# A decoder block in split float32: order of the last attention slots, and the first weight quarter in float32

## The edit

Last slots. On TensorE the transposes of the third norm move from slot b + 60, after the output product, to slot b + 61, ahead of it; the fifth stays behind the output product of slot 64. On ScalarE the copy of the attention's transposed probabilities comes first, then the copy of the norm's transposes and the next norm (both ahead of the exponentials); the stacking copies move behind the exponentials. On VectorE the second part of the last rotary tile moves behind the masking. On GpSimd the inverse root (power) of the third norm moves behind the slot's scaling of probabilities and behind the stacking of slots 62 and 63. Start. The first of four quarters of the weight product reads the float32 chunks as they are loaded, one float32 matmul for three split ones; its two chunks are neither rounded nor subtracted, the loads that reuse their buffers wait for this product, and eight idle matmuls run instead of nine.

```diff
@@ sync: load_chunk
+                elif c >= CH_A + RAW:
+                    sp.wait_ge(wlo, c - CH_A - RAW + 1)
                 elif c >= CH_A:
-                    sp.wait_ge(wlo, c - CH_A + 1)
+                    sp.wait_ge(raw_prod, 1)
@@ tensor
-            for i in range(9):
+            for i in range(8):
                 pe.matmul(ps[:, 7, 0:P], idle[:], idle[:], start=True, stop=True)
+            def raw_product():
+                pe.wait_ge(in_stg[0], 16)
+                pe.wait_ge(in_stg[1], 16)
+                for m in range(KC):
+                    mm = pe.matmul(ps[:, m, :], stg[:, 0, m * P:(m + 1) * P], stg[:, 1, :], start=True,
+                                   stop=False)
+                mm.then_inc(raw_prod, 1)
...
-            for k in range(KC - 1):
+            raw_product()
+            for k in range(RAW // 2, KC - 1):
                 weight_product(k)
@@ tensor: slot
+                if TAIL + 3 <= n <= SLOTS:
+                    transpose_c(n - TAIL - 3)
                 if n >= 2:
...
-                if TAIL + 2 <= n <= SLOTS:
-                    transpose_c(n - TAIL - 2)
+                if n == SLOTS:
+                    transpose_c(4)
@@ scalar: slot
-                if TAIL + 3 <= n <= SLOTS:
-                    split_c(n - TAIL - 3)
                 if n == TAIL + 2:
                     norm_c(0)
                 if 1 <= n <= SLOTS:
                     split_p(n - 1, turn)
-                if TAIL + 3 <= n < TAIL + 6:
-                    stack_hi(n - TAIL - 2)
+                if TAIL + 3 <= n <= SLOTS:
+                    split_c(n - TAIL - 3)
+                    norm_c(n - TAIL - 2)
                 if n == SLOTS:
-                    norm_c(B - 4)
                     for i in range(3):
                         down_hi(i)
...
-                if n == TAIL + 2:
-                    stack_hi(0)
-                if TAIL + 2 <= n <= SLOTS and n != SLOTS - 1:
-                    norm_c(n - TAIL - 1)
+                if TAIL + 2 <= n < TAIL + 6:
+                    stack_hi(n - TAIL - 2)
+                if n == SLOTS:
+                    norm_c(B - 3)
@@ vector: slot
-                if n == TAIL + 1:
-                    rope(2 * KV * TE - 1, turn, (1,))
...
                 if n == TAIL + 1:
-                    rope(2 * KV * TE - 1, turn, (2,))
+                    rope(2 * KV * TE - 1, turn, (1, 2))
@@ gpsimd: tail
             for n in tail_slots:
-                if n >= TAIL + 2:
-                    inverse(2, n - TAIL - 1)
                 slot(n)
-                if n == TAIL + 1:
-                    inverse(2, 0)
-                    gate_up_lo(0, 1)
...
                 if n == TAIL + 4:
                     pool.wait_ge(normd, n + 1)
                     stack_lo(bg_s, bg_raw, bs_hi, 2, bg_lod)
                 if n == TAIL + 5:
                     pool.wait_ge(normd, n + 1)
                     stack_lo(bu_s, bu_raw, bs_hi, 4, bu_lod)
+                if n >= TAIL + 1:
+                    inverse(2, n - TAIL - 1)
+                if n == TAIL + 1:
+                    gate_up_lo(0, 1)
...
```

More of the change, by code:

```diff
@@ L40 @@
 CH_A, CH_CTX = 8, 8
+RAW = 2
 CH0 = CH_A + CH_CTX
@@ L230, in decoder_block @@
         chunk_hi, chunk_lo, wlo = sem("chunk_hi"), sem("chunk_lo"), sem("wlo")
+        raw_prod = sem("raw_prod")
         agg, vepd, powd = sem("agg"), sem("vepd"), sem("powd")
@@ L468, in _ @@
             pe.wait_ge(idle_set, 1)
-            for i in range(9):
+            for i in range(8):
                 pe.matmul(ps[:, 7, 0:P], idle[:], idle[:], start=True, stop=True)
+            def raw_product():
[5 more added lines that the diff above has]
+                mm.then_inc(raw_prod, 1)
             def weight_product(k):
-                pe.wait_ge(chunk_hi, 2 * k + 2)
-                pe.wait_ge(wlo, 2 * k + 2)
+                pe.wait_ge(chunk_hi, 2 * k + 2 - RAW)
+                pe.wait_ge(wlo, 2 * k + 2 - RAW)
                 for m in range(KC):
@@ L752, in chunk @@
                 if c == CH_A:
-                    act.wait_ge(wlo, CH_A)
+                    act.wait_ge(wlo, CH_A - RAW)
                 if c >= CH0:
@@ L771, in load_table @@
                                function)
-            for c in range(CH_A - 2):
+            for c in range(RAW, CH_A - 2):
                 chunk(c)
@@ L1109, in weight_lo @@
             def weight_lo(c):
-                dve.wait_ge(chunk_hi, c + 1)
+                dve.wait_ge(chunk_hi, c + 1 - RAW)
                 hi, lo = chunk_dst(c)
@@ L1408, in chunk @@
             def chunk(c, turn=None):
-                pool.wait_ge(chunk_hi, at(c + 1, CPT, turn))
+                pool.wait_ge(chunk_hi, at(c + 1 - RAW, CPT, turn))
                 hi, lo = chunk_dst(c)
@@ L1544, in _ @@
                     stack_lo(bu_s, bu_raw, bs_hi, 4, bu_lod)
+                if n >= TAIL + 1:
+                    inverse(2, n - TAIL - 1)
+                if n == TAIL + 1:
+                    gate_up_lo(0, 1)
+                if n == TAIL + 2:
+                    gate_up_lo(1, 0)
+                if n == TAIL + 3:
+                    gate_up_lo(1, 1)
             inverse(2, B - 1)
```

## The computation

```python
# x, ctx: 8 x 128 x 512 float32
attn = (w1 @ w2.T) * sparse_mask                     # 512 x 512
x = x + gelu(layernorm(x) @ attn + b2)
q, k, v = layernorm(x) @ wq, ctx @ wk, ctx @ wv      # 32 query heads, 8 key heads of 128, rotary on q and k
x = x + softmax(q @ k.T / sqrt(128) + mask) @ v @ wo
g = silu(lin(layernorm(x), w1q, a1, b1)) * lin(layernorm(x), w3q, a3, b3)
x = x + lin(g, w2q, a2, b2)      # lin: x @ tile(w, (1, 4)).T + 0.5 * x @ A.T @ B.T
```

## Where the time went without the edit

| what | value |
|---|---|
| median time | 707.75 us |
| profiled execution | 709.52 us, span in the trace 707.7 us |
| TensorE busy | 700.2 us (99%) |
| VectorE, ScalarE, GpSimd busy | 482.8, 320.9, 353.3 us (68%, 45%, 50%) |
| chain that ended last | PE 93%, DVE 3%, POOL 2%, ACT 1% |
| DMA share in the first 16 us | 0.88 of 16 engines |

### One profiled run, no edit

How to read it: one execution, slowest core, us unless ns; L and a number is a source line. 1 busy time by engine, 2 the same in 40 slices (tenths; PEclk the granted TensorE clock), 3 DMA queues, 4 the chain that set the end, 5 groups by cost and what they waited for, 6 DMA issues and landing times.

```text
span 707.7 us, 11825 instructions
## 1 busy us (share of the span) xinstructions
PE 700.2 (99%) x3634; PEld 585.0 (83%) x3634; DVE 482.8 (68%) x1294; ACT 320.9 (45%) x941; POOL 353.3 (50%) x304
## 2 busy tenths in 40 slices
PE   9999999999999999999999999999999999999998
PEld 7788888888888888888888888888888888866775
DVE  5978676566666665666657656676656668769966
ACT  5875534443433343434344434343434346865432
POOL 1599743363654442636443425364524345648543
PEclk9999999999999999999999999999999999999999
DMA  8433311011211010102110101111101015000011
GB/s 303 141 90 104 90 31 31 16 45 30 75 45 31 18 31 26 45 30 60 45 45 16 30 30 45 30 45 45 61 16 31 1 41 164 0 1 1 0 60 60
DMA packets 19775, 35.51 MB, mean 50 GB/s; under 512 B 2651, under 2 KB 3931, under 8 KB 19731
## 3 DMA queue, kind: packets, MB, share of 16 engines
q1 hardware_dynamic: 19731, 35.01, 16.2%
HBM read 32.91 MB, written 2.10 MB: 49 GB/s over the span
## 4 chain that ended last, share of the span: by engine, by line
PE 93%; DVE 3%; POOL 2%; ACT 1%; issue 1%; DMA 0%; DVEq 0%; SPq 0%; ACTq 0%
PE ps L263 26%; PE ps L265 26%; PE ps L264 26%; PE ps L583 7%; PE ps L594 4%; PE ps L660 2%; PE ps L636 1%; POOL xres L1426 1%; POOL rstd L1420 1%; PE ps L570 1%; DVE o_l L1234 1%; ACT pr L950 0%; PE ps L489 0%; DVE xT_l L1089 0%; DMA stg<-in_stream 0%
## 5 line engine op out<-in xcount | busy, mean ns | idle before, releaser
L1491 POOL TENSOR_TENSOR pr<-pr,rc 128x512 f32<-128x512 f32 x64 | 66.7, 1042 | 277.3 <-DVE rc L1274 277.3
L897 ACT CAST pT_h<-ps 128x512 fp32r<-128x512 f32 x64 | 37.6, 587 | 241.0 <-PE ps L594 241.0
L1222 DVE TENSOR_TENSOR pT_l<-ps,pT_h 128x512 fp32r<-128x512 f32 x64 | 44.3, 692 | 101.1 <-ACT pT_h L897 101.1
L263 PE MATMUL ps<-wo_h,o_h 128*128 128x512 f32 x256 | 106.0, 414 | 1.5 <-DVE o_l L1234 1.2
L1431 POOL TENSOR_TENSOR qr<-qr,rot 128x512 f32<-128x512 f32 x80 | 102.5, 1289 | 3.8 <-DVE rot L1166 3.7
L263 PE MATMUL ps<-xT_h,wq_h 128*128 128x512 f32 x256 | 104.1, 406 | 0.0
L950 ACT ACTIVATE pr<-pr,nmx 128x128 f32<-128x128 f32 x256 | 100.0, 395 | 2.9 <-DVE nmx L1253 2.8
L265 PE MATMUL ps<-wo_h,o_l 128*128 128x512 f32 x256 | 100.4, 392 | 0.0
L264 PE MATMUL ps<-wo_l,o_h 128*128 128x512 f32 x256 | 100.2, 391 | 0.0
L265 PE MATMUL ps<-xT_h,wq_l 128*128 128x512 f32 x256 | 100.1, 391 | 0.0
L264 PE MATMUL ps<-xT_l,wq_h 128*128 128x512 f32 x256 | 99.7, 389 | 0.0
(11 more groups left out here) (156 smaller groups left out, 1522.8 us busy)
## 6 DMA issues: line engine op xcount, KB each, us to landing
stg<-in_stream SPq DMA_DIRECT2D x92, 256.0 KB, 2.6
xres<-in_x SPq DMA_DIRECT2D x8, 256.0 KB, 8.7
out<-ost SPq DMA_DIRECT2D x7, 256.0 KB, 2.1
first_w<-in_stream SPq DMA_DIRECT2D x4, 256.0 KB, 5.7
spm<-in_spmask SPq DMA_DIRECT2D x1, 1024.0 KB, 8.6
g_raw<-in_w1q SPq DMA_DIRECT2D x1, 688.0 KB, 3.7
g_raw<-in_w3q SPq DMA_DIRECT2D x1, 688.0 KB, 4.0
bg_raw<-in_bg_rows SPq DMA_DIRECT2D x1, 516.0 KB, 6.2
```

Source lines behind the costliest of these rows:

```text
L263: pe.matmul(dst, a_hi, b_hi, start=first, stop=False)
L1222: dve.tensor_tensor(pT_l[:], ps[:, 4, :], f(pT_h[:]), ALU.subtract).then_inc(pT_lod, 1)
L1491: pool.tensor_tensor(pr[:, n % 2], pr[:, n % 2], rc[:, n % 2, :].rearrange("p (h a) -> p h a", a=1) .to_broadcast([P, HG, P]), ALU.mult).t ...
```

## Timing with the edit

Change in run time: +0.56%.

| | before | after |
|---|---|---|
| median time | 707.7 us (707.37 to 709.41, 6 executions) | 711.89 us (711.48 to 712.5, 6 executions) |
| profiled execution, its span | 709.52 us, 707.7 us | 711.64 us, 709.9 us |

The ratio is 1.0056 (95% interval 1.0043 to 1.0069): 4 us slower. Between the two profiled executions the difference is only 2.1 us. The one before took 1.8 us longer than the median of its kernel; the one after, 711.64 us, lies 0.25 us under its kernel's median.

What follows compares the result with a forecast made beforehand. The prediction took TensorE to bound the start and the last slots. From 707.75 us it added 3.2 for the last slots and took off 1.2 for the start: 709.75, predicted as 709.8 us, range 708.2 to 711.4.

Steps and rivals of the forecast that it cites:

- The power behind the stacking holds ScalarE: Slots 62 to 64: ScalarE waits for GpSimd's power, so TensorE's transposes of scores start near 623.0, not 620.48: 2.5 us lost.
- The second stacking holds the transposes of the fifth norm: Slots 63 to 64: the second stacking (3.13 us) delays the power for the fifth transpose, ahead of the value product: 0.7 us more.
- The whole tail: Last slots: later powers and exponentials, with the second stacking, together add 3.2 us.
- The new order saves 0.3 us of waits for the output's rest in slots 60 to 62: TensorE, slots 60 to 62: transposes of the third norm ahead of output products hide about 0.3 us of waiting for o_l.
- The float32 quarter gains 1.2 us at the start: Start: fast clock near 7 us ends the quarter at 9.2, gaining 1.2 us (7 in 10); otherwise 0.2 us lost.
- TensorE bounds both places: Start and last slots: TensorE, busy 99% of the span, sets the time; what delays it there moves the end.
- The way named for a time that is not slower: Mis-sized slack hides most of the stacking, covered waits (1.3 us) pay the rest; with the start, 706.5 us.

## Review

### Why the prediction was right in its direction and wrong in its size

The main cause of the measured 4.2 us is that GpSimd makes the power of the third norm behind the 3.15 us stacking in slots 62 and 63: ScalarE waits for it ahead of the exponentials, and TensorE is idle for 3.37 us. With that order alone put back, the changed kernel took 707.72 us against 707.54 before. With the slots of the change alone the kernel took 711.25 us, with the start alone 707.48 us.

- *The power behind the stacking holds ScalarE, and so the exponentials of slot 63: TensorE's last transposes of probabilities come 2.5 us late.* Right. ScalarE stood idle for 2.06 us until the power came, and TensorE for 3.37 us ahead of these transposes. Measured from the scores of slot 59, they came 2.66 us later than before (the sum of 1.65 us ahead and 1.01 us behind).
- *The second stacking holds the transposes of the fifth norm, 0.7 us more.* Right in its mechanism, too small. From the last transposes of probabilities to the low-rank product it took 1.15 us longer than before (6.43 for 5.28). Beside the wait for the norm (1.2 us where it is seen alone) this stretch had a lowered clock that the prediction didn't have: after 3.4 us without work the granted clock was 0.50 between 622 and 624. The two lie over each other. Against the 4.83 us that the stretch takes with both powers ahead of the stackings, the wait alone costs 1.4 us, the clock alone 1.6, and both together 1.6. The order with both powers put back is 0.45 us quicker here than the kernel before, so 1.15 us were left. The whole tail was 3.8 us, where 3.2 were predicted.
- *The new order saves 0.3 us of waits for the output's rest in slots 60 to 62.* Right. From the scores of slot 59 to those of slot 63 it took 0.77 us less, of which 0.47 us is one group of transposes that moved out of slot 60 to slot 64; 0.3 us is left. TensorE's waits for the rest of 0.29 us in slot 61 and of 0.63 us in slot 64 went; waits of 0.3 us for the scaled probabilities came in slots 62 and 63.
- *The float32 quarter gains 1.2 us at the start, if the fast clock comes near 7 us.* This is the step that failed. Its condition came true: in the changed kernel's trace the float32 matmuls run at the fast interval from about 7.1 us on, and the quarter ended at 9.3 us, 1.3 us ahead of the trace before. (9.2 were predicted; by the prediction's own prices a clock that rises at 7.0 gives 9.4, and the 1.2 us fit that figure.) Its gain didn't come: with the start alone changed the kernel took 707.48 us against 707.54. The term was the difference to a profile in which the slow interval of 0.43 us lasted until 10.2 us. That execution took 709.52 us, 1.8 us over the median of 707.75 us that the sum began with. In another profiled execution of the same kernel the interval was 0.23 us from 5.98 on, and its split quarter ended at 8.5 us, ahead of the float32 one. The saving was counted from an execution whose clock rose late and taken off the time of the usual ones, which by their times had it already. Both numbers, 709.52 and 707.75, were there to be compared.
- *TensorE bounds both places.* Right in the last slots, only in part at the start. In the execution whose clock rose early VectorE waited 0.27 us for the sparse mask and TensorE then 0.59 us for VectorE. Where the float32 quarter ended 0.8 us ahead of the split one, TensorE's first product with masked weights came only 0.38 us sooner.

Corrected in the two terms that were off (3.8 for 3.2 in the tail, 0 for 1.2 at the start), the sum is 707.75 + 3.8 = 711.55 us; measured were 711.9, and the 0.3 us between them are left unexplained, within the spread of the executions (711.48 to 712.5). The forecast was 709.8 us, and its range ended at 711.4, 0.5 us short; without the term of the start a range as wide would have held the time. The way named for a time that is not slower, slack that hides the stacking, wasn't there: with both powers behind the stackings no execution of the changed kernel took under 711.4 us.

On the clock, the Trainium skill, TensorE: Matmul & The Clock Gate, section "What's actually happening", says that "the default state is throttled, and activity releases the throttle", and that the point of the change moves between executions, as what watches the activity doesn't start with the kernel. The traces agree: with the same idle products ahead, one program had 0.23 us intervals from 5.98 us in one execution and from 10.2 us in another, and after 3.4 us of idle time the granted clock fell to 0.50 in two profiled executions and stayed at 1.00 in a third. The same section gives ±500 ns for how far the point of the change moves; here it moved by more than 4 us, and the traces decide.

### What to carry to other kernels

Before a saving is read from a profile, compare the profiled execution's own time with the median: where they differ by more than the term in question, the stretch may look otherwise in most executions, and the term has to be taken from the usual one. When a short operation moves behind a long one on a helper engine, follow its result to the next engine whose work stands in a fixed order: here 0.55 us of power behind 3.15 us of stacking held eight instructions that had nothing to do with it. And before counting on one of two fixes, ask what else covers the same stretch: with the second power alone put ahead of its stacking the kernel was still 3.6 us slower than before, where 4.2 us was the whole loss, as the clock lowered by the first idle time took the place of the second wait.

### What the runs showed of the hardware

- The rise of TensorE's clock at the start falls at different times in executions of one program: near 5.9 us and near 10.2 us for the kernel before, and the profiled executions differ by 2.0 us (707.51 and 709.52). The granted clock of the windows is 1.00 in those first microseconds all the same; the interval between matmuls of 512 columns (0.43 or 0.23 us) shows the level.
- In the five profiled executions that begin with the float32 quarter, its matmuls ran at the fast rate from about 7.1 us on in two, from about 6.5 and 5.2 us in two more, and in one from the first, at 4.24 us.
- After 3.37 us of idle time the granted clock was lowered in two of the three profiles that had such a gap, for about 3 us of work: in one as the work began again, in the other about 1.3 us later. After 1.27 us it was not lowered.
- A float32 matmul of 512 columns took 0.9 us or less at the fast clock: the low-rank input product has four of them in 3.59 us. The first quarter as four such matmuls, with the start alone changed, ran from 4.6 to 9.3 us with the clock rising near 7 us; as twelve split ones at the fast interval it ran from 5.7 to 8.5 us.
